# Last cross-attention projection, norm and MLP of a fused block in batch groups of 3 + 1 instead of 2 + 2, with a new order of steps

### What is the reference?

```python
# layer 0
nx = layer_norm(x); ev = softmax(nx@Wq @ (ctx@Wk).T * H**-0.5) @ (ctx@Wv)
combined = concat([nx, ev, cond])                 # 3 x 128 features
h = silu(combined @ e_w1[e] + e_b1[e])            # three experts, 256 wide
routed = sum_e softmax(combined @ router_W + b)[e] * (h @ e_w2[e] + e_b2[e])
x = x + sigmoid(silu(combined@gate_w1+b1)@gate_w2+b2) * (routed @ out_w + out_b)
# layer 1
x = x + gate_a * (self_attention(modulate(ln(x))) @ W_proj + b_proj)
x = x + cross_attention(ln(x) @ W_qc, ln(ctx) @ W_kvc) @ W_cproj + b_cproj
x = x + gate_m * (gelu(modulate(ln(x)) @ W_mlp1 + b_mlp1) @ W_mlp2 + b_mlp2)
```

### Which lines change?

The second half's four batches, in the cross-attention projection, the last norm and the MLP, are cut into a group of three (batches 4 to 6) and one of one (batch 7), in place of 4, 5 and 6, 7. The buffer of the MLP's hidden rows is cut accordingly. Nothing that is computed changes, nor the number of matmul columns. All four lists of the order are new: among other things `consts` (VectorE) comes earlier, the second half's `probs`, `expert` and `values` work comes after the first scores, `attn_proj` follows its `attn_t` more closely, and `guard_t` comes after the last `probs1` of an item.

```diff
 NORMS = [("x", 0, HB), ("x", HB, HB), ("c", 0, HB), ("c", HB, HB), ("1", 0, HB), ("1", HB, HB), ("2", 0, HB),
-         ("2", HB, HB), ("3", 0, HB), ("3", HB, 2), ("3", HB + 2, 2)]
+         ("2", HB, HB), ("3", 0, HB), ("3", HB, 3), ("3", HB + 3, 1)]
 
...
-OUTS = [(0, 0, HB), (0, HB, HB), (1, 0, HB), (1, HB, 2), (1, HB + 2, 2)]
+OUTS = [(0, 0, HB), (0, HB, HB), (1, 0, HB), (1, HB, 3), (1, HB + 3, 1)]
...
-MLPS = [(0, HB, 8), (HB, 2, 9), (HB + 2, 2, 10)]
+MLPS = [(0, HB, 8), (HB, 3, 9), (HB + 3, 1, 10)]
...
 START = [
-    ("stats", 0), ("v0_out", 0), ("warm", 6), ("warm", 4), ("late_rows",), ("kq_w",), ("late_rows_out",),
-    ("v0", 0), ("kq_w_out",), ("norm", 0), ("hat_out", 0), ("stats", 1), ("kq_out", 0), ("kq_out", 1), ("norm", 1),
...
+    ("warm", 6), ("stats", 0), ("v0_out", 0), ("hat_out", 0), ("norm", 0), ("kq_w_out",), ("late_rows_out",),
+    ("warm", 4), ("late_rows",), ("stats", 1), ("kq_w",), ("v0", 0), ("hat", 0), ("kq_out", 0), ("kq_out", 1),
+    ("split", 0), ("s0_out", 0), ("row_cols_out",), ("p0", 0), ("p0_t_out", 0), ("kq", 0), ("kq", 1),
...
-    ("sel", 1, 2), ("values_out", 1), ("hidden", 1, 4), ("values", 1), ("sel", 1, 3), ("hidden", 1, 5),
-    ("sel_out", 1, 1), ("scores", 0, 0), ("scores", 0, 1), ("scores", 0, 2), ("hidden_out", 1, 3),
-    ("sel_out", 1, 2), ("values", 2), ("scores", 0, 3), ("expert", 4), ("scores_out", 0, 0), ("scores_out", 0, 1),
-    ("guard_t", 0), ("scores_out", 0, 2), ("scores_out", 0, 3), ("expert", 5), ("values_out", 2)]
+    ("hidden_out", 1, 4), ("hidden_out", 1, 5), ("sel", 1, 2), ("values_out", 1), ("sel", 1, 3), ("hidden", 1, 3),
+    ("hidden", 1, 4), ("hidden", 1, 5), ("scores_out", 0, 0), ("scores", 0, 0), ("scores_out", 0, 1),
+    ("scores", 0, 1), ("scores", 0, 2), ("scores", 0, 3), ("scores_out", 0, 2)]
...
 ITEM = [
-    ("scores", 1, 0), ("scores", 1, 1), ("scores", 1, 2), ("scores", 1, 3), ("probs1", 0, 0), ("scores_out", 1, 0),
-    ("scores_out", 1, 1), ("scores_out", 1, 2), ("scores_out", 1, 3), ("probs1_out", 0, 0), ("probs1", 0, 1),
-    ("probs1", 0, 2), ("probs1_out", 0, 1), ("mix", -1), ("guard_t", 1), ("probs1", 0, 3), ("probs1_out", 0, 2),
-    ("mix_out", -1), ("probs1_out", 0, 3), ("guard_t_out", 1)]
+    ("scores", 1, 0), ("scores", 1, 1), ("scores_out", 1, 0), ("scores", 1, 2), ("scores", 1, 3), ("probs1", 0, 0),
+    ("scores_out", 1, 1), ("scores_out", 1, 2), ("probs1_out", 0, 0), ("probs1", 0, 1), ("scores_out", 1, 3),
+    ("probs1_out", 0, 1), ("probs1", 0, 2), ("mix", -1), ("probs1", 0, 3), ("probs1_out", 0, 2),
+    ("probs1_out", 0, 3), ("guard_t", 1), ("mix_out", -1), ("guard_t_out", 1)]
...
 SIDE_WORK = {
-    (0, 3): [("sel_out", 1, 3), ("expert", 6), ("expert_out", 4), ("guard_t_out", 0)],
-    (0, 5): [("expert_out", 5), ("hidden_out", 1, 4)],
-    (0, 6): [("expert_out", 6), ("expert", 7)],
-    (0, 8): [("hidden_out", 1, 5)],
+    (0, 1): [("probs", 1), ("expert", 4), ("values", 2), ("guard_t", 0), ("expert", 5), ("scores_out", 0, 3)],
+    (0, 2): [("probs_out", 1)],
+    (0, 3): [("router_p", 1), ("guard_t_out", 0)],
...
-    (5, 3): [("attn_t", 0)],
-    (5, 7): [("attn_t_out", 0)],
-    (5, 10): [("attn_proj", 0)],
-    (5, 11): [("attn_proj_out", 0)],
...
-    (13, 14): [("attn_proj", 2)],
-    (13, 19): [("attn_proj_out", 2), ("keep", 8)],
-    (13, 20): [("stats", 8)],
-    (14, 19): [("attn_t_out", 3), ("gate_rows", 3), ("gate_rows_out", 3)],
-    (15, 2): [("attn_t", 3)],
-    (15, 4): [("norm", 8)],
-    (15, 6): [("attn_proj", 3)],
-    (15, 8): [("hat", 8)],
+    (13, 7): [("attn_proj", 2)],
+    (13, 14): [("attn_proj_out", 2)],
+    (13, 18): [("stats", 8)],
+    (14, 6): [("gate_rows_out", 2)],
+    (14, 12): [("keep", 8)],
+    (14, 16): [("gate_rows_out", 3)],
+    (15, 1): [("norm", 8), ("gate_rows", 3)],
+    (15, 10): [("hat", 8)],
     (15, 11): [("hat_out", 8)],
-    (15, 12): [("attn_proj_out", 3), ("stats", 9)],
-    (15, 16): [("mlp1", 0, 0)],
-    (15, 18): [("keep", 9), ("norm", 9), ("mlp1", 0, 1), ("mlp1", 0, 2), ("mlp1", 0, 3)],
-    (15, 19): [("mlp1_out", 0, 0)],
-    (15, 20): [("hat", 9), ("mlp1_out", 0, 1), ("mlp1_out", 0, 2)]}
...
+    (0, 1): [("probs", 1), ("expert", 4), ("values", 2), ("guard_t", 0), ("expert", 5), ("scores_out", 0, 3)],
+    (0, 2): [("probs_out", 1)],
+    (0, 3): [("router_p", 1), ("guard_t_out", 0)],
+    (0, 5): [("values_out", 2), ("expert", 6), ("expert_out", 4), ("expert_out", 5)],
+    (0, 6): [("expert", 7)],
+    (0, 7): [("expert_out", 6)],
+    (0, 8): [("expert_out", 7)],
     (0, 9): [("gate2", 1)],
-    (0, 11): [("gate2_out", 1)],
-    (0, 12): [("expert_out", 7)],
-    (0, 18): [("delta", 1), ("stats", 5)],
-    (0, 20): [("gate_rows_out", 0), ("gate_rows", 0)],
-    (1, 8): [("gate_rows", 1)],
-    (1, 9): [("keep", 5), ("norm", 5)],
-    (1, 15): [("hat", 5)],
-    (1, 17): [("gate_rows_out", 1)],
-    (1, 18): [("hat_out", 5)],
-    (2, 5): [("proj", 2)],
-    (2, 9): [("proj_out", 2)],
-    (2, 13): [("proj", 3), ("proj_out", 3), ("sel_out", 2, 0), ("sel", 2, 0), ("sel", 2, 1), ("sel_out", 2, 1),
-        ("sel", 2, 2), ("sel", 2, 3)],
-    (2, 14): [("sel_out", 2, 2)],
-    (2, 16): [("sel", 3, 0), ("sel_out", 2, 3)],
-    (2, 17): [("sel", 3, 1)],
-    (2, 19): [("sel", 3, 2), ("values", 3)],
-    (2, 20): [("sel", 3, 3), ("proj", 4)],
-    (3, 1): [("sel_out", 3, 0)],
-    (3, 2): [("sel_out", 3, 1)],
-    (3, 4): [("values_out", 3)],
-    (3, 6): [("sel_out", 3, 2), ("sel_out", 3, 3), ("proj_out", 4)],
-    (3, 14): [("sel", 4, 0)],
-    (3, 17): [("sel", 4, 1)],
-    (4, 4): [("sel_out", 4, 0)],
-    (5, 3): [("attn_t", 0)],
-    (5, 7): [("attn_t_out", 0)],
-    (5, 10): [("attn_proj", 0)],
-    (5, 11): [("attn_proj_out", 0)],
-    (5, 12): [("sel", 4, 2), ("sel_out", 4, 1)],
-    (5, 13): [("stats", 6)],
-    (5, 16): [("sel", 4, 3)],
-    (5, 18): [("sel_out", 4, 2), ("keep", 6)],
-    (5, 20): [("sel_out", 4, 3)],
-    (6, 3): [("gate_rows", 2), ("norm", 6)],
-    (6, 10): [("hat_out", 6)],
-    (6, 11): [("hat", 6)],
-    (6, 12): [("proj", 5)],
-    (6, 14): [("proj_out", 5)],
-    (6, 16): [("sel", 5, 0)],
-    (6, 17): [("sel", 5, 1)],
-    (6, 18): [("sel", 5, 2), ("sel_out", 5, 0), ("sel", 5, 3)],
-    (6, 20): [("proj", 6)],
-    (7, 4): [("sel_out", 5, 1)],
-    (7, 5): [("sel_out", 5, 2)],
-    (7, 7): [("sel_out", 5, 3)],
-    (7, 9): [("proj_out", 6)],
-    (7, 18): [("sel", 6, 0)],
-    (8, 15): [("gate_rows_out", 2)],
-    (8, 16): [("sel_out", 6, 0), ("sel", 6, 1)],
-    (9, 2): [("attn_t", 1)],
-    (9, 3): [("attn_t_out", 1)],
-    (9, 5): [("attn_proj", 1), ("sel_out", 6, 1)],
-    (9, 11): [("sel", 6, 2)],
-    (9, 12): [("attn_proj_out", 1), ("stats", 7)],
-    (9, 17): [("sel_out", 6, 2), ("keep", 7)],
-    (9, 20): [("sel", 6, 3), ("norm", 7)],
-    (10, 1): [("sel_out", 6, 3)],
-    (10, 10): [("hat_out", 7)],
-    (10, 11): [("hat", 7)],
-    (10, 12): [("proj_out", 7), ("proj", 7)],
-    (10, 17): [("sel", 7, 0), ("sel", 7, 1), ("sel_out", 7, 0), ("sel", 7, 2)],
-    (10, 18): [("sel_out", 7, 1), ("sel_out", 7, 2), ("sel_out", 7, 3)],
-    (10, 20): [("sel", 7, 3)],
-    (12, 19): [("attn_t_out", 2)],
+    (0, 10): [("gate2_out", 1)],
+    (0, 11): [("delta", 1), ("gate_rows", 0)],
...
+    (5, 5): [("attn_t", 0)],
+    (5, 6): [("attn_t_out", 0), ("attn_proj", 0)],
+    (5, 12): [("attn_proj_out", 0)],
...
+    (9, 4): [("attn_t_out", 1), ("attn_t", 1)],
+    (9, 6): [("attn_proj", 1)],
...
+    (13, 7): [("attn_proj", 2)],
+    (13, 14): [("attn_proj_out", 2)],
+    (13, 18): [("stats", 8)],
+    (14, 6): [("gate_rows_out", 2)],
+    (14, 12): [("keep", 8)],
+    (14, 16): [("gate_rows_out", 3)],
+    (15, 1): [("norm", 8), ("gate_rows", 3)],
+    (15, 10): [("hat", 8)],
     (15, 11): [("hat_out", 8)],
-    (15, 12): [("attn_proj_out", 3), ("stats", 9)],
-    (15, 16): [("mlp1", 0, 0)],
-    (15, 18): [("keep", 9), ("norm", 9), ("mlp1", 0, 1), ("mlp1", 0, 2), ("mlp1", 0, 3)],
-    (15, 19): [("mlp1_out", 0, 0)],
-    (15, 20): [("hat", 9), ("mlp1_out", 0, 1), ("mlp1_out", 0, 2)]}
+    (15, 15): [("mlp1", 0, 0)],
+    (15, 16): [("mlp1", 0, 1)],
+    (15, 18): [("attn_t", 3), ("attn_t_out", 3), ("mlp1_out", 0, 0), ("mlp1_out", 0, 1), ("mlp1_out", 0, 2)],
+    (15, 19): [("mlp1", 0, 2)],
+    (15, 20): [("keep", 9), ("attn_t_out", 4), ("attn_proj_out", 3), ("stats", 9), ("attn_proj", 3),
+        ("mlp1", 0, 3)]}

 END = [
-    ("hat_out", 9), ("mlp2", 0, 0), ("mlp1_out", 0, 3), ("mlp2", 0, 1), ("attn_t_out", 4), ("attn_proj_out", 4),
-    ("attn_t", 4), ("mlp1_out", 1, 0), ("mlp1", 1, 0), ("stats", 10), ("mlp1", 1, 1), ("attn_proj", 4),
-    ("mlp2", 0, 2), ("mlp1", 1, 2), ("mlp2", 0, 3), ("mlp1_out", 1, 1), ("keep", 10), ("mlp1_out", 1, 2),
-    ("mlp2", 1, 0), ("mlp1", 1, 3), ("norm", 10), ("mlp1_out", 1, 3), ("hat", 10), ("mlp2", 1, 1), ("mlp2_out", 0),
-    ("hat_out", 10), ("mlp2", 1, 2), ("mlp2", 1, 3), ("mlp1", 2, 0), ("mlp1", 2, 1), ("mlp1", 2, 2),
```

(92 more changed lines are left out.)

### What did one profiled run look like?

How to read it: one execution, slowest core, us unless ns; L and a number is a source line. 1 busy time by engine, 2 the same in 40 slices (tenths; PEclk the granted TensorE clock), 3 DMA queues, 4 the chain that set the end, 5 groups by cost and what they waited for, 6 DMA issues and landing times.

```text
span 195.8 us, 4352 instructions
## 1 busy us (share of the span) xinstructions
PE 185.3 (95%) x1558; PEld 134.0 (68%) x1558; DVE 145.0 (74%) x376; ACT 141.8 (72%) x303; POOL 112.2 (57%) x125
## 2 busy tenths in 40 slices
PE   6999999999999999889999999999997999799993
PEld 6788644893546798566776766667655677576983
DVE  2763459377757699996899998799987889963451
ACT  4553457824878707999888889789967897899751
POOL 1379939400102532877588797398676898986010
PEclk9999999999999999999999999999999999999999
DMA  4993000000001460401244421455131553100011
GB/s 151 366 410 139 0 0 3 3 0 0 0 0 30 98 144 0 110 18 39 54 110 109 110 65 47 100 114 110 28 83 26 129 111 74 44 0 0 5 54 54
DMA packets 7558, 14.39 MB, mean 73 GB/s; under 512 B 1521, under 2 KB 2033, under 8 KB 7537
## 3 DMA queue, kind: packets, MB, share of 16 engines
q1 hardware_dynamic: 7536, 14.12, 26.7%
HBM read 5.20 MB, written 0.52 MB: 29 GB/s over the span
## 4 chain that ended last, share of the span: by engine, by line
PE 67%; DVE 24%; issue 6%; ACT 2%; POOL 0%; DVEq 0%; POOLq 0%; ACTq 0%
DVE guard L1032 9%; PE banks L526 6%; PE banks L527 5%; PE banks L597 5%; PE banks L652 4%; PE banks L691 4%; PE banks L447 4%; PE banks L788 4%; PE banks L774 4%; PE banks L708 3%; PE banks L660 3%; PE banks L711 3%; DVE hat L891 3%; PE banks L662 3%; DVE first_sb L1055 2%
## 5 line engine op out<-in xcount | busy, mean ns | idle before, releaser
L1319 POOL TENSOR_TENSOR arena<-arena 128x512 f16<-128x512 f32 x64 | 72.9, 1163 | 22.7 <-ACT arena L1207 22.6
L1204 ACT ACTIVATE arena<-banks 128x512 f32<-128x512 f32 x64 | 39.7, 620 | 8.1 <-PE banks L711 8.0
L1032 DVE TENSOR_REDUCE guard<-banks 128x4 f32<-128x512 f32 x64 | 39.8, 682 | 2.6 <-PE banks L691 2.4
L1207 ACT ACTIVATE arena<-banks 128x512 f16<-128x512 f32 x64 | 40.0, 625 | 0.0
L708 PE MATMUL banks<-diag,slots 128*128 128x512 f32 x64 | 30.1, 471 | 2.0 <-DVE guard_t L1042 1.6
L711 PE MATMUL banks<-guard_t,head_sel 128*128 128x128 bf16 x256 | 25.4, 222 | 0.0
L711 PEld LDWEIGHTS banks<-guard_t,head_sel 128*128 128x128 bf16 x256 | 14.5, 98 | 10.5 <-issue 7.4
L691 PE MATMUL banks<-diag,slots 128*128 128x512 f32 x64 | 20.3, 424 | 1.1 <-ACT slots L1193 1.0
L1142 ACT ACTIVATE arena<-banks,abias 128x128 f32<-128x128 f32 x56 | 15.6, 385 | 7.0 <-PE banks L527 6.8
L1274 POOL TENSOR_SCALAR var_eps<-moments 128x4 f32<-128x4 f32 (+1 forms) x11 | 3.0, 275 | 29.2 <-DVE moments L879 25.6
L708 PEld LDWEIGHTS banks<-diag,slots 128*128 128x128 f32 x64 | 12.5, 196 | 6.0 <-DVE guard_t L1042 4.1
(11 more groups left out here) (167 smaller groups left out, 393.0 us busy)
## 6 DMA issues: line engine op xcount, KB each, us to landing
diag<-slots SPq DMA_DIRECT2D x48, 128.0 KB, 2.4
diag<-slots SPq DMA_DIRECT2D x32, 64.0 KB, 2.0
hidden_sb<-in_hidden_w_dram SPq DMA_DIRECT2D x1, 768.0 KB, 8.4
layer_sb<-in_layer_dram SPq DMA_DIRECT2D x1, 768.0 KB, 10.3
late_sb<-in_late_dram SPq DMA_DIRECT2D x1, 640.0 KB, 10.2
hidden_sb<-in_hidden_w_dram SPq DMA_DIRECT2D x1, 580.5 KB, 6.2
res<-in_x_dram SPq DMA_DIRECT2D x2, 256.0 KB, 3.6
arena<-in_ctx_turned_dram SPq DMA_DIRECT2D x2, 256.0 KB, 4.2
```

What stands on the lines that cost most here:

```text
L1032: dve.tensor_reduce(guard[:, i % 2, c * HC:(c + 1) * HC], by_batch(bank(("scores", i, c))), AX_X, ALU.max, negate=True).then_inc(S["scores ...
L1204: act.activation(pf[:, n % PR, :], bank(("probs1", i, c)), ACT.Exp, scale=SCALE1)
L1207: act.activation(ph[:, i % 2, c, :], bank(("probs1", i, c)), ACT.Exp, scale=SCALE1)\
L1319: pool.tensor_tensor(pl[:, i % 2, c, :], pf[:, n % PR, :], ph[:, i % 2, c, :], ALU.subtract)\
```

### How long did it take before?

| | |
|---|---|
| median of three runs | 197.88 us (197.80 to 199.15) |
| profiled execution: time, span | 197.64 us, 195.8 us |
| TensorE matmul busy | 185.3 us (95%) |
| VectorE, ScalarE, GpSimd busy | 145.0 (74%), 141.8 (72%), 112.2 us (57%) |
| chain that ended last, by engine | TensorE 67%, VectorE 24%, issue 6%, ScalarE 2% |

### Did it help?

The kernel now needs 0.82% more time.

| | before | after |
|---|---|---|
| median, 10 executions each | 198.62 us | 199.69 us |
| ratio, 95% interval | 1 | 1.0082 (1.0058 to 1.0106) |
| profiled execution: span | 195.8 us | 197.9 us |
| TensorE busy | 185.3 us | 186.1 us |

The change made the kernel 0.8% slower, about 1.6 us by the ratio; the two medians lie 1.07 us apart (1.0054). The ten times before lie in two groups, 197.4 to 197.9 us and 198.6 to 199.3 us, so the direction is clearer than the size. 196.8 us had been forecast. Ratios leave out slow executions, of which there was one (211.0 us at a granted clock of 0.85, in the experiment with a bank free).

A forecast was written before the change was run, and what follows sets the result against it. TensorE was taken to bound the kernel, busy 185.3 of 195.8 us. From 197.9 us, 0.4 (tail), 0.5 (165 to 175 us) and 0.2 us (70 to 85 us) were taken off: about 196.8 us, range 194.4 to 199.9.

The forecast's parts named there:

- standing still: TensorE's idle time before its last matmul: 0.5 us less in 165 to 175 us, about 0.2 us less in 70 to 85.
- Only two things can move: Whole kernel: with no matmul column removed, only TensorE's idle time and the tail behind its last matmul could change.
- a small gain: In 70 to 85 us: `consts` coming earlier gives time, the second half's router coming later takes it; about 0.2 us less.
- The 0.2 us that were forecast in 70 to 85 us: Idle time of TensorE won back where VectorE is busy 14.32 of 15 us and keeps experts, gate and norm.
- The tail: Behind the last MLP matmul: gate multiply and addition about 0.2 us each, with a smaller store; 0.4 us less.
- The half microsecond from the end of the attention items: In 165 to 175 us: three-batch sum, statistics and norm move behind the last attention item, unloading VectorE; 0.5 us back.
- The forecast way to slower: Three waits of 0.7 us at projections, 1 us at the last norm, less 0.4 us tail: 200.5 us; over 1% slower 0.18.
- The room above 196.8 us: Upper part of the range, to 199.9 us: less work to cover each new chain, and other small waits either way.

### Why was the prediction wrong?

- **Main cause of the 0.8%: a wait for a PSUM bank in the start, which the forecast had not looked for.** The new start stands so that all eight banks are unread when TensorE comes to a transpose at about 25.5 us. It waits 0.86 us for ScalarE's first SiLU to read one, and that SiLU has a table load of 1.28 us ahead of it. With the read of one other bank put into ScalarE's idle time, and nothing else changed but which bank is claimed, the kernel took 1.0025 times the time before in place of 1.0082. So 0.57 of the 0.82% were this one wait, give or take 0.3, or 1.0 us between the medians (199.69 and 198.65 us). And with the new order only up to the fourth attention item, and all else as before, the kernel was as slow as the whole change (1.0089, interval 1.0056 to 1.0123).

- **The step that failed: "standing still", as a sum of what the kernel before showed.** The forecast took the two stretches in which TensorE stood still before, 70 to 85 us and 165 to 175 us, took 0.7 us off them, and left the start out, where TensorE was busy all of the time. Up to its last matmul TensorE stood still 1.64 us longer (9.16 us against 7.52), not 0.7 us less. A new order is not bound to make its waits where the old one had them. The start had no idle time to win, but it had some to lose: 4.00 of 4 us busy from 24 to 28 us before, 3.14 after.

- **"Only two things can move" left out a third.** TensorE's busy time was taken as given, as no matmul column goes. The profile counts 186.13 us after and 185.27 before, 0.86 us more. Some tenths of that lie in the traced execution: its two transposes at 5.9 us took 0.64 us, before 0.38, and its trace has the full clock from 6.83 us on, before from 5.85. The rest was not isolated.

- **`consts` (constant tables) earlier on VectorE was read as a small gain.** It is part of what kept the banks unread: VectorE was in it from 21.5 us and read the bank of `w2_out 0` only at 28.70 us. An engine with idle time on average (74% busy) still held up a bank, since it works its list in order. That moving `consts` alone would have freed the bank was not tried; freeing another one was. The 0.2 us that were forecast in 70 to 85 us did not come: that row looks better, 14.13 us busy against 13.60, but the kernel is 1.5 us behind there, and from the last score reduction of item 0 to that of item 3 TensorE stood still 1.52 us, before 1.44.

- **The tail was forecast rightly in sum, 0.4 us, with some luck.** From the last matmul to the end of the span it fell from 3.06 to 2.64 us. The two VectorE operations, which had been halved to 0.2 us each, became 0.31 and 0.29 us from 0.44 and 0.42, so they gave 0.26 us; what lies behind them, the store, gave the other 0.16.

- **The half microsecond from the end of the attention items did not come.** It was argued that the three-batch group would unload VectorE there. With the old order up to the thirteenth item and only the end new, VectorE was indeed less busy from 165 to 175 us, 7.78 us against 8.73, and TensorE stood still longer all the same, 1.88 us against 1.30. It waited 1.8 us for VectorE's `guard_t` (the split row maxima) behind 160 us, its last MLP matmul ended 1.08 us late, the shorter tail gave 0.42 back, and the kernel took 1.0022 times the time before (1.0001 to 1.0043). So the end alone costs about 0.2%, which is what was left with the bank freed (1.0025). The traces suggest why, but no run isolates it: before, TensorE had the two transposes of `attn_t 3` (0.44 us) to do while VectorE came to the last `guard_t`; a group of three needs one more item, so they come later, and TensorE waits 1.06 us in one piece.

- **The forecast way to slower named the wrong place.** It had waits of 0.7 us at the three projections and of 1 us at the last norm (its sum of 200.5 us comes to 200.6). Behind 160 us the change shows 0.2 us for a projection (line 760) and none for a norm. With the new order through the thirteenth item but the old groups of two and two the kernel still took 1.0096 times the time before (1.0079 to 1.0113), so the price is not in the groups in the main. What the middle, items 4 to 12, costs stays open: one pair of kernels puts 0.36% there, another 0.07%, with intervals of 0.2 to 0.3% each way.

- **That the time lay inside the forecast range, 194.4 to 199.9 us, was luck.** The room above 196.8 us had been left for waits at the projections and the norm and for small ones anywhere, not for this one.

### What carries over to other kernels?

When a new order of steps is judged, ask at every claim of a buffer who has to read it first, and where that reader stands in its own engine's list: a step with no data in common with a slow one waits for it all the same once all buffers are out. Check the stretches in which the bottleneck never waits as carefully as those in which it does, since they can only get worse. Here a wait of 0.9 us early, on the engine that is busy 95% of the time, came through to the end whole; moving the waiting step only passed the wait to the next claim, and an earlier read by an idle engine took it away.

### What was not expected of the hardware?

When the waiting transpose was moved behind one more matmul, TensorE stood still 0.58 us and then ran the twelve passes of 8 columns of `mod` (the modulation) in 1.48 us. Right after, its granted clock was 0.50 over 30 to 32 us, which is 1.2 GHz of 2.4, and two matmuls of 512 columns in two passes each took from 28.79 to 31.75 us; before, two such took 1.8 us. It was back at 1.00 by 34 us, and 1.7 us of full clock were missing, twice the wait that the edit was to take away. In the kernel before, `mod` ran without a wait ahead of it, at 21.13 us, and the clock stayed at 1.00; in the change, where the transpose and a matmul of 512 columns lie between the wait of 0.86 us and `mod`, it stayed at 1.00 in the profiled execution. The Trainium skill (TensorE: Matmul & The Clock Gate, What's actually happening) states that the clock is granted by how busy the array has been of late, at 1.2 or 2.4 GHz; the rows here agree on both levels. The profile counts TensorE as busy in the whole 2 us stretch in which the clock fell (28 to 30 us, 0.85), so the busy figure gave no warning; the wait and the narrow passes ahead of it are what the trace shows, and which of the two it took was not tested.

The same shortfall, a granted clock of 0.991 over the execution, stands against four of five executions of that kernel, two of six with the new order up to the fourth item, and one of ten of the change (200.97 us), but against none of the 33 of the kernel before whose clock is on record. The ones of the latter two kernels were not traced, so that it falls at the same place there is not shown.
